# An image's mix added to the output array by accumulating transfers instead of on VectorE

## The diff under test

Stage D stores y in `out` itself, and `block_out` and its loads go. With the next image's stage C (and in the tail) the mix is copied from PSUM to the staging slot, ps4 by ScalarE (`fill`) and ps5 by VectorE (`mix_add`), and GpSimd issues a transfer that adds the slot to the 512 KB of `out` (`add_mix`). A slot is written again when its last accumulating transfer has landed (`slot_free`). GpSimd issues the four adding transfers of a block ahead of the 18 for `ends`, which wait for the block's convolutions. Two first transfers of 128 float16 values into a tile `token` start the counts of `y_added`.

```diff
-XQ = 3 * NCH
+XQ = 2 * NCH
...
-        y_dram = nc.dram_tensor("block_out", [KH, P, PIX], F32, kind="Internal").ap()
...
-        YI = 16 * NCH
+        YI = 16 * NCH // 2
...
+        def slot_free(engine, n, j, g):
+            engine.wait_ge(y_out[g % 2], (n - 1) * YI + (YI + 16))
+            engine.wait_ge(y_added[g % 2], (n - 1) * YI + j * 32 + 16 * (g // 2 + 1))
...
-            def load_y(n, j, s):
-                sp.wait_ge(x_used, n * XQ + j * 4 + (NCH + 1 + s))
+            def start_mix(n):
+                sp.wait_ge(l_dve, (n - 1) * LD + LD)
                 sp.sem_inc(passed["sp"], 1)
-                sp.dma_start(xr[s], y_dram[:, :, bass.ds((j * 4 + s) * CHUNK, CHUNK)].rearrange("h p x -> p h x"))\
-                    .then_inc(x_in[s], 16)
-
-            def store_out(n, j, s):
-
-                sp.wait_ge(x_used, n * XQ + j * 4 + (NCH + CX + 1 + s))
-                sp.sem_inc(passed["sp"], 1)
-                sp.dma_start(out_d[bass.ds(n - 1, 1), :, :, bass.ds((j * 4 + s) * CHUNK, CHUNK)]
-                             .rearrange("n h p x -> p (n h) x"), yst[s % 2]).then_inc(y_out[s % 2], 16)
-
-            def start_mix(n, gated):
-                for i in range(2):
-                    sp.wait_ge(y_out[i], (n - 1) * YI + (YI // 2 + 16))
-                    sp.sem_inc(passed["sp"], 1)
-                for s in range(2):
-                    load_y(n, 0, s)
-                sp.wait_ge(l_dve, (n - 1) * LD + LD)
                 sp.wait_ge(l_act, (n - 1) * LA + LA)
                 sp.sem_inc(passed["sp"], 1)
                 sp.dma_start(e_dram.rearrange("m y x -> y m x"), enh_hl.rearrange("p t m x -> p (t m) x"))\
@@ -343,20 +331,12 @@
                 sp.sem_inc(passed["sp"], 1)
                 for i in range(2):
                     load_enhanced(0, i)
-                if gated:
-                    sp.wait_ge(fc_dve, n * FD + FD)
+
+            def mix_group(n, j, s):
+                if s % 2:
+                    sp.wait_ge(mix_ready, (n - 1) * NCH + j * 4 + (s + 1))
                     sp.sem_inc(passed["sp"], 1)
-                for s in range(2, 4):
-                    load_y(n, 0, s)
-
-            def mix_group(n, j, s, more):
-                store_out(n, j, s)
-                if more:
-                    load_y(n, j + 1, s)
-                    if s % 2:
-                        sp.wait_ge(mix_ready, (n - 1) * NCH + j * 4 + (s + 1))
-                        sp.sem_inc(passed["sp"], 1)
-                        load_enhanced(j + 1, s // 2)
+                    load_enhanced(j + 1, s // 2)
...
-                    sp.dma_start(y_dram[:, :, bass.ds((j * 4 + s) * CHUNK, CHUNK)].rearrange("h p x -> p h x"),
-                                 yst[s % 2]).then_inc(y_out[s % 2], 16)
+                    sp.dma_start(out_d[bass.ds(n, 1), :, :, bass.ds((j * 4 + s) * CHUNK, CHUNK)]
+                                 .rearrange("n h p x -> p (n h) x"), yst[s % 2]).then_inc(y_out[s % 2], 16)
...
+            def add_mix(n, j, g):
+
+                pool.wait_ge(filled, (n - 1) * (2 * NCH) + j * 8 + (2 * (g + 1) + C2))
+                pool.sem_inc(passed["pool"], 1)
+                pool.dma_start(out_d[bass.ds(n - 1, 1), :, :, bass.ds((j * 4 + g) * CHUNK, CHUNK)].rearrange("n h p x -> p (n h) x"),
+                               yst[g % 2], accum_op=ALU.add).then_inc(y_added[g % 2], 16)
+
+            def phase_c(n, mix):
                 pool.wait_ge(hi_done, n * NCH + NCH)
                 pool.wait_ge(lo_done, n * NCH + (NCH + C2))
                 pool.sem_inc(passed["pool"], 1)
@@ -491,9 +473,16 @@
                     load_ends(i, i)
                 with pool.Fori(0, NCB // 2 - 1) as jj:
                     for i in range(2):
+                        if mix:
+                            for g in range(4):
+                                add_mix(n, jj * 2 + i, g)
                         pool.wait_ge(conv_ready, n * P + jj * (2 * CB) + ((i + 1) * CB + CY))
                         pool.sem_inc(passed["pool"], 1)
                         load_ends(jj * 2 + (i + 2), i)
+                if mix:
+                    for j in range(NCB - 2, NCB):
+                        for g in range(4):
+                            add_mix(n, j, g)
...
-            with pool.Fori(0, B) as n:
-                phase_c(n)
+            phase_c(0, False)
+            phase_d(0)
+            with pool.Fori(1, B) as n:
+                phase_c(n, True)
                 phase_d(n)
+            with pool.Fori(0, J4) as j:
+                for g in range(4):
+                    add_mix(B, j, g)
 
...
+            def fill(n, j, g):
+
+                act.wait_ge(mix_ready, (n - 1) * NCH + j * 4 + (g + 1))
+                slot_free(act, n, j, g)
+                S.copy(yst[g % 2][:, 0, :], ps[4][:, :]).then_inc(filled, 1)
+
...
                             high_taps(n, jj * 8 + (i * 4 + g + 2), g % 2)
+                    if mix:
+                        fill(n, jj * 2 + i, g)
                     if more or i == 0:
                         side_piece(jj * 2 + (i + 1), 1 - i, g)
...
             def mix_add(n, j, g):
 
                 dve.wait_ge(mix_ready, (n - 1) * NCH + j * 4 + (g + 1))
-                dve.wait_ge(x_in[g], n * XI + j * 16 + (XI1 + 16))
-                dve.sem_inc(passed["dve"], 1)
-                dve.wait_ge(y_out[g % 2], (n - 1) * YI + j * 32 + (YI // 2 + 16 * (g // 2 + 1)))
-                for h in range(KH):
-                    ins = V.tensor_tensor(yst[g % 2][:, h, :], ps[4 + h][:, :], xr[g][:, h, :], ALU.add)
-                ins.then_inc(x_used, 1)
+                slot_free(dve, n, j, g)
+                V.tensor_copy(yst[g % 2][:, 1, :], ps[5][:, :]).then_inc(filled, 1)
...
                     dve.wait_ge(y_out[g], n * YI + j * 32 + 16 * (s // 2 + 1))
+                    dve.wait_ge(y_added[g], n * YI + 16)
...
-                pe.wait_ge(x_used, n * XQ + j * 4 + (NCH + CX + g))
+                pe.wait_ge(filled, (n - 1) * (2 * NCH) + j * 8 + (2 * g + C2))
```

More of the change, by code:

```diff
@@ L189, in build @@
         hp = sb("hp", [1, NBINS + 2])
+        token = sb("token", [1, 2 * P], F16)
         pc = sb("pc", [1, 16])
@@ L234, in build @@
         e_out, e_in = sem("e_out"), [sem(f"e_in{i}") for i in range(2)]
-        mix_ready = sem("mix_ready")
+        mix_ready, filled = sem("mix_ready"), sem("filled")
+        y_added = [sem(f"y_added{s}") for s in range(2)]
         passed = {e: sem("passed_" + e) for e in ("sp", "pool", "act", "dve", "pe")}
@@ L288, in phase_a @@
                     for i in range(2):
-                        sp.wait_ge(y_out[i], (n - 1) * YI + (YI // 2 + 16))
+                        sp.wait_ge(y_out[i], (n - 1) * YI + (YI + 16))
                         sp.sem_inc(passed["sp"], 1)
@@ L368, in phase_c @@
                 if mix:
-                    start_mix(n, True)
+                    start_mix(n)
                 with sp.Fori(0, J4 - 1) as j:
@@ L373, in phase_c @@
                         if mix:
-                            mix_group(n, j, g, True)
+                            mix_group(n, j, g)
                 for g in range(4):
                     conv_group(n, J4 - 1, g)
-                    if mix:
-                        mix_group(n, J4 - 1, g, False)
                     if g == 1:
@@ L388, in phase_d @@
                     sp.wait_ge(g_out[s], n * (16 * P // 4) + 16 * (P // 4 + 1))
-                sp.wait_ge(x_used, n * XQ + (CX + 2 * NCH))
+                sp.wait_ge(x_used, n * XQ + (CX + NCH))
                 sp.sem_inc(passed["sp"], 1)
@@ L393, in load_d @@
                     load_g(j, s)
-                    load_x(n, 2, j, s)
+                    load_x(n, 1, j, s)
                 def load_g(j, s, free=True):
@@ L403, in store_y @@
                 def store_y(j, s):
-                    sp.wait_ge(x_used, n * XQ + j * 4 + (s + 1 + 2 * NCH + CX))
+                    sp.wait_ge(x_used, n * XQ + j * 4 + (s + 1 + NCH + CX))
                     sp.sem_inc(passed["sp"], 1)
-                    sp.dma_start(y_dram[:, :, bass.ds((j * 4 + s) * CHUNK, CHUNK)].rearrange("h p x -> p h x"),
-                                 yst[s % 2]).then_inc(y_out[s % 2], 16)
+                    sp.dma_start(out_d[bass.ds(n, 1), :, :, bass.ds((j * 4 + s) * CHUNK, CHUNK)]
+                                 .rearrange("n h p x -> p (n h) x"), yst[s % 2]).then_inc(y_out[s % 2], 16)
                 sp.dma_start(gl[0].rearrange("p (x f) -> p x f", x=NTX)[EARLY:P], g_dram[EARLY:P, :, 0, 0, :])\
                     .then_inc(g_in[0], 16)
-                load_x(n, 2, 0, 0)
+                load_x(n, 1, 0, 0)
                 for s in range(1, 3):
                     load_g(0, s, False)
-                    load_x(n, 2, 0, s)
+                    load_x(n, 1, 0, s)
                 load_g(0, 3, False)
-                load_x(n, 2, 0, 3)
+                load_x(n, 1, 0, 3)
                 store_y(0, 0)
@@ L431, in _ @@
             phase_a(0, False)
-            for s in range(XSLOTS):
```

(39 more changed lines are left out.)

## The computation

```python
# layer 0 (conv block)
h = relu(einsum('bchw,oc->bohw', x, pw1_w) + pw1_b)
...
sel = (h * mask[:, :, None, None])[:, :k]            # k = 128
...                                                  # depthwise 3x3, 5x5, 7x7, taps scaled per image
out = einsum('bchw,oc->bohw', fused, sel_pw) + pw_b[None, :, None, None]
x = out + residual                                   # y
# layer 1 (spectral enhancement)
x_proj = einsum('bchw,mc->bmhw', x, w_in)            # 16 maps
f = fftshift(fft2(x_proj))
...                                                  # histogram of directions, two peaks, gain map
x_enh = ifft2(ifftshift(f * gain)).real
return x + einsum('bmhw,cm->bchw', x_enh, w_out)     # y + mix
```

## The kernel as it stood

| | before |
|---|---|
| median of three runs | 4974.69 us |
| profiled execution | 4970.51 us |
| its span | 4968.7 us |
| PE busy | 4360.4 us (88%) |
| DVE busy | 2919.8 us (59%) |
| ACT busy | 2603.8 us (52%) |
| POOL busy | 1470.2 us (30%) |
| DMA traffic | 1209.74 MB, mean 243 GB/s |
| chain that ended last | PE 58%, DVE 13%, issue 12%, DMA 6% |

### Its profile

One profiled execution on the slowest core, in us unless ns is written; L12 is line 12 of the kernel. 1 busy time (PEld: TensorE's weight loads), 2 busy tenths in 40 slices (PEclk: granted clock), 3 DMA queues, 4 the chain that ended last, 5 costly groups with the idle time before them and its releaser, 6 DMA issues.

```text
span 4968.7 us, 107018 instructions
## 1 busy us (share of the span) xinstructions
PE 4360.4 (88%) x31816; PEld 3041.2 (61%) x31816; DVE 2919.8 (59%) x5667; ACT 2603.8 (52%) x4329; POOL 1470.2 (30%) x1416
## 2 busy tenths in 40 slices
PE   8789988899888998899988999889998899888963
PEld 4676557665676656766567555675566665666641
DVE  5772479524795257942679336882368724687233
ACT  5664456544565455653556445565356544565410
POOL 1435113350143402434033430325212251133500
PEclk9899999999999999999999999999998999999975
DMA  5369539994499845998469974799647996399938
GB/s 163 119 217 331 197 105 317 315 328 170 130 320 318 294 172 153 320 323 289 147 188 315 330 240 154 231 311 331 218 146 246 309 335 209 119 288 323 328 106 283
DMA packets 872687, 1209.74 MB, mean 243 GB/s; under 512 B 122734, under 2 KB 519583, under 8 KB 872384
## 3 DMA queue, kind: packets, MB, share of 16 engines
q1 hardware_dynamic: 823232, 1167.98, 70.4%
q0 software_dynamic: 49152, 37.87, 3.6%
HBM read 689.64 MB, written 478.15 MB: 235 GB/s over the span
## 4 chain that ended last, share of the span: by engine, by line
PE 58%; DVE 13%; issue 12%; DMA 6%; ACT 4%; SPq 3%; POOL 2%; DVEq 1%; ACTq 0%; POOLq 0%
PE ps L1292 19%; PE ps L1302 9%; PE ps L1239 6%; PE ps L1151 6%; DMA conv_out<-work 4%; PE ps L1135 3%; DVE work L865 3%; PE ps L1120 2%; ACT side L564 2%; PE ps L1158 2%; PE ps L1140 2%; DVE work L870 2%; DVE yst L890 2%; PE ps L1324 1%; DVE work L713 1%
## 5 line engine op out<-in xcount | busy, mean ns | idle before, releaser
L1239 PE MATMUL ps<-work,arena 128*128 128x384 f16 x3072 | 1071.7, 349 | 111.2 <-DVE work L870 72.7
L922 DVE SCALAR_TENSOR_TENSOR yst<-ps,xr 128x512 f32<-128x512 f32 x512 | 329.9, 686 | 1055.9 <-PE ps L1292 1004.9
L1239 PE MATMUL ps<-work,side 128*128 128x224 f16 x3072 | 828.7, 270 | 89.5 <-ACT side L564 89.5
L467 POOL DMA_DIRECT2D ends<-arena x384 | 209.1, 547 | 2290.1 <-DVE arena L722 1360.8
L1292 PE MATMUL ps<-work,pwh 128*128 128x512 f16 x3072 | 755.3, 383 | 68.1 <-issue 65.6
L591 ACT COPY work<-ps 128x384 f32<-128x384 f32 x1024 | 483.1, 488 | 574.8 <-PE ps L1239 371.1
L1239 PE MATMUL ps<-work,ends 128*128 128x192 f16 x3072 | 784.1, 255 | 0.0
L865 DVE TENSOR_TENSOR work<-work,k_mask 128x2304 f16<-128x2304 f16 x512 | 692.4, 1352 | 4.9 <-PE ps L1239 1.2
L1239 PEld LDWEIGHTS ps<-work,arena 128*128 (+1 forms) x3072 | 445.9, 145 | 235.8 <-issue 207.3
L502 POOL TENSOR_TENSOR work<-work 128x1536 f16<-128x1536 f32 x128 | 396.8, 3100 | 648.0 <-ACT work L616 648.0
L1292 PEld LDWEIGHTS ps<-work,pwh 128*128 128x128 f16 x3072 | 302.5, 104 | 381.9 <-issue 83.7
(11 more groups left out here) (184 smaller groups left out, 6945.9 us busy)
## 6 DMA issues: line engine op xcount, KB each, us to landing
xr<-in_x SPq DMA_DIRECT2D x512, 512.0 KB, 7.3
conv_out<-work SPq DMA_DIRECT2D x1024, 192.0 KB, 4.1
block_out<-yst SPq DMA_DIRECT2D x256, 512.0 KB, 5.8
xr<-block_out SPq DMA_DIRECT2D x256, 512.0 KB, 5.6
out<-yst SPq DMA_DIRECT2D x256, 512.0 KB, 4.2
arena<-conv_out SPq DMA_DIRECT2D x128, 768.0 KB, 8.1
work<-conv_out SPq DMA_DIRECT2D x120, 768.0 KB, 7.9
work<-in_onehot SPq DMA_DIRECT2D x64, 720.0 KB, 4.1
```

Source lines behind the costliest of these rows:

```text
L922: ins = V.scalar_tensor_tensor(out=yst[g][:, h, :], in0=ps[2 * g + h][:, :], scalar=1.0 / (PW1_SCALE * PW_SCALE), in1=xr[s][:, h, :], op0= ...
L1239: return T.matmul(out, lhs, rhs, start=start, stop=stop, skip_group_check=True)
```

## Timing with the edit

The kernel now needs 3.5% more time.

The change makes the kernel slower: 5144.02 us median of four runs (5141.93 to 5144.45) beside 4971.64 us for the kernel before on the same chips, a ratio of 1.0346 with a 95% interval of 1.0328 to 1.0364. The span of the profiled execution went from 4968.7 to 5142.2 us, by 173.5 us.

A forecast was written before the change was run, and what follows sets the result against it. Transfers were taken as the limit in stage C and tail, with a new slot loop. Stage C's 110 to 170 us and the tail's 50 us more summed to near 5150 us; predicted 5130 us, range 4880 to 5450.

The forecast's parts named there:

- Stage C, forecast at 110 to 170 us: Stage C: 8 blocks in 7 images lose 2 to 3 us each, about 110 to 170 us more.
- the tail, forecast at 50: Tail: the slot loop alone sets the pace, 5.2 us a chunk, 168 us against 114, 50 us more.
- Traffic and DMA share stay: Stage C (DMA share 0.96) and tail (0.90): an accumulating transfer must read what it adds to, so both stay.
- This loop: Stage C slot: fill, GpSimd issue, landing, next fill; 18 small transfers delay it, so a fill waits some 3 us.
- has room for its copy: Stage C: ScalarE, busy 134 of 218 us, was said to have room for the new copy.
- The other side: Addition costs little more than plain store, lands in 5 to 6 us; stage C near 190, total 4830 us; faster 0.23.

## Afterwards

### Why the prediction came out close, and by which errors

Forecast were 5130 us, in a range of 4880 to 5450; measured were 5144.0 us. The total is close by luck: two terms were too high, a third was left out, and the errors nearly cancelled. Stage C, forecast at 110 to 170 us more, gained 94; the tail, forecast at 50, gained 29; and the gap between stages C and D, at nothing, gained 54.

- **The main cause.** The addition itself. With the accumulate alone taken away, the same 512 KB stored plainly from the same slots in the same order, the kernel took 4910.9 us, 233 us less than the changed kernel and 1.3% less than the one before. The adding transfer keeps the DMA engines busy 1.9 us longer per transfer (178 ns for a packet of 2 KB, a plain one takes 84), and so uses up what the removed load would have given: all queues together took 3692 us of the 16 engines' time before and 3764 us after. Most of this is plain amount of work: with a plain store and, in stage C, a plain load of the same size that nothing uses, the kernel took 5060.0 us. That is 84 us under the changed kernel, about half of them in the tail, which had no such load. It is also still 1.7% over the kernel before, and that part is not the addition's: it comes with the rest of the change (ScalarE's new copy, two slots, the mix's stores issued by GpSimd), and how it divides is not shown.
- **"Traffic and DMA share stay": right for the share.** The share of the DMA engines in stage C went from 0.97 to 0.92. It was right about time, not about counted bytes, which fell from 309 to 212 GB/s in that stage and from 1209.74 to 1075.51 MB in all.
- **Stage C, forecast at 110 to 170 us: too high, and wrong in mechanism.** It gained 94 us (215.9 beside 202.5 us, seven times). The prediction had GpSimd, kept by its 18 small transfers, sending the first mix of a block late, so that the fill two groups later waits for its slot. Those waits exist (ScalarE 6.6, VectorE 8.5 us per image), but they are not what sets the stage: with four slots in place of two they vanished and the stage stayed at 216.3 us, and with the small transfers spread between the others they vanished too and it got longer, 224.3 us. This loop, and its cause in GpSimd's order, was the first step that failed.

  What the stage follows, in every kernel whose ScalarE has the new copy, is ScalarE. Its work per group of 4 channels, 5.2 us with the copy, fills the group's time, so that every wait of it for a transfer, be it the slot or the store of a convolution result, reaches the matmuls at the edge of a block of 16 channels, where they need the tile `side` that ScalarE copies (169.5 us of such waits, 89.5 before). ScalarE's work and its waits for transfers were 174 us per image in the changed kernel, 160 with the plain store, 171 with store and idle load, 173 with four slots and 183 with the small transfers spread; stage C was 215.9, 197.1, 211.6, 216.3 and 224.3 us. Before, they were 164 us and the stage 202.5. This is read from the traces; no run changed these waits alone.

  The sentence that ScalarE, busy 134 of 218 us, has room for its copy was the second step that failed: with the copies of both halves on VectorE the edge came back to nearly its old length (3.34 us after its first channel, 4.89 with the copy on ScalarE, 3.08 before), though VectorE gave most of that back, and the stage took 213.5 us. With four slots besides, it took 211.0 us, and the edge was long again (4.66 us) without any copy on ScalarE; why is open.
- **How stage C's 13.4 us per image divide.** With both copies on VectorE and four slots it was 211.0 us; that gives 4.9 us to ScalarE's copy and the slots together, and 8.5 us to the adding transfer in place of a load and a store. The other cut, a plain store and an idle load inside the changed kernel, gives 211.6 us, so 4.3 us to the adding transfer beyond its share of DMA work. The two cuts don't add, since the parts hide each other. Seen at TensorE, where stage C had the same 1152 convolution matmuls per image, 9.6 of the 13.4 us are time in which no matmul ran and 3.8 us are longer matmul time (180.1 to 183.9 us of matmuls busy, means of seven images): the granted clock was at its lower level of 1.2 GHz for 50 us of an image's stage C, and for 24 us before.
- **The gap from the last convolution to stage D: not foreseen, 54 us in all.** It grew from 18.6 to 26.3 us. With the plain store it was 18.9 us, so it belongs to the addition. Here, from the timeline of the kernel after, is the end of an image's stage C (start, length, engine, line, idle time and its releaser; L592 copies convolution results, L465 is an adding transfer, L387 the first load of stage D):

```profile
2201.98 0.48 ACT L592 COPY work<-ps 128x384 f32<-128x384 f32 x1 [5.36 <-DMA conv_out<-work]
2203.20 0.48 ACT L592 COPY work<-ps 128x384 f32<-128x384 f32 x1 [0.74 <-DMA conv_out<-work]
2205.20 0.48 ACT L592 COPY work<-ps 128x384 f32<-128x384 f32 x1 [1.52 <-DMA conv_out<-work]
2206.37 0.48 ACT L592 COPY work<-ps 128x384 f32<-128x384 f32 x1 [0.69 <-DMA conv_out<-work]
2206.75 0.59 ACT L585 COPY yst<-ps 128x512 f32<-128x512 f32 x1
2208.06 1.19 POOL L465 DMA_DIRECT2D out<-yst  x1 [9.52 <-ACT yst L585]
2208.97 0.61 SPq L387 DMA_DIRECT2D work<-conv_out  x1
...
2214.84 1.47 ACT L619 CAST work<-work 128x1536 f16<-128x1536 f32 x1 [7.50 <-DMA work<-conv_out]
```

  And the same place before the change, where the last convolution matmul started at 2148.7 us:

```profile
2148.93 0.48 ACT L591 COPY work<-ps 128x384 f32<-128x384 f32 x1 [0.27 <-PE ps L1239]
...
2152.44 0.64 SPq L409 DMA_DIRECT2D work<-conv_out  x1
...
2155.49 1.47 ACT L616 CAST work<-work 128x1536 f16<-128x1536 f32 x1 [6.08 <-DMA work<-conv_out]
```

  After the change the last convolution matmul started at 2200.2 us. Its result is copied 6.2 us after that start, where it was 0.3 us before the change: ScalarE waits for the stores of the results in front of it, which share the engines with an adding transfer issued at 2197.3 us. So SyncE's first load of stage D goes out at 2208.97, 8.8 us after that matmul, where it was 3.8 us. The last adding transfer is issued 0.9 us ahead of it, and what ScalarE waits for comes 5.9 us after the issue and not 3.1 us.
- **The tail, forecast at 50 us more: 29 us.** The mechanism was right. A chunk of 512 pixels was to take 5.2 us, at a landing of 8 to 9 us; the landing was 6.2 us there and a chunk took 3.82 us. With four slots a chunk took 2.63 us, so two slots were indeed what bound it. The 3.6 us per chunk read for before were also too much: the window held some of the transforms ahead of the tail, and the chunks themselves took 3.10 us.
- **The other side, 4830 us if the addition cost little more than a plain store.** A plain store itself gives 4910.9 us, with stage C at 197.1 us, so even then the 4830 us and a stage of 190 us were too low. Stage C had been read from a window of 218 us that holds the gap to stage D too; the stage alone was 202.5 us. And the addition lands in 6.6 us and costs 233 us more than the plain store.

### What to carry to other kernels

In this kernel an accumulating transfer took away a load and an add on an engine, but not the DMA engines' time (178 ns for a packet of 2 KB, 84 for a plain one): count it as two plain transfers, whatever the byte counters say, and put it where those engines have time to spare. Where they are near saturation (a share of 0.92 to 0.97 here), look at whose stores stand beside it and which in-order engine waits for them, since this is where the price appears; and give it as many slots as its longer landing needs, above all where nothing else runs beside it. An engine that is busy for two thirds of a stage, as ScalarE was, may have no room at all within the groups whose pace it sets: hold its work against the time of one group.

### What was not expected of the hardware

- The counters take an adding transfer once: 134 MB on GpSimd's queue with the addition and without it, and HBM read 555.42 MB in both kernels.
- An adding transfer of 512 KB was cut into packets of 2048 bytes, the plain one from the same slot into packets of 4096 bytes (171 ns each in the median). Its issue took GpSimd 1224 ns, the plain one's 741 ns.
- In stage C a plain store of 512 KB beside an idle load landed in 6.0 us, nearly as late as the adding transfer (6.6 us); in the tail, where little else ran, the two took 3.2 and 6.2 us.
- The matmuls' wait at the block's edge costs more than its length. In the timeline after one of them, of 3.27 us, the matmuls are slow:

```profile
2040.60 0.38 PE L1239 MATMUL ps<-work,side 128*128 128x224 f16 x1 [3.27 <-ACT side L559]
2040.78 0.36 PE L1239 MATMUL ps<-work,ends 128*128 128x192 f16 x1
2040.94 0.52 PE L1239 MATMUL ps<-work,arena 128*128 128x384 f16 x1
...
2045.56 0.33 PE L1239 MATMUL ps<-work,arena 128*128 128x384 f16 x1
2045.72 0.26 PE L1239 MATMUL ps<-work,side 128*128 128x224 f16 x1
```

```profile
2040.60:2045.30 4.70, 4.70 (x27) 3.64 (x28) 2.21 (x5) 1.11 (x3) 4.70 (x9) 0.50 1.11 225
2046.90:2050.00 3.10, 3.10 (x29) 2.94 (x29) 2.67 (x5) 1.84 (x4) 2.82 (x5) 1.00 0.77 223
```

  The granted clock is 0.50 in the 4.7 us after the wait (the level of 1.2 GHz) and 1.00 (2.4 GHz) from 2046.9 us on; three matmuls start every 0.67 us and then every 0.34 us. The kernel before had such dips too, after shorter waits (at most 2.5 us for a side piece): its granted clock over the run was 0.936 and that of the kernel after 0.913. The longer matmul time is 3.8 of the 13.4 us by which stage C of an image grew.
